# A state-space block with a 6-bit FFN on one core: a list per engine, one addition per output tile, and a mean-free output weight

**Profile.** The page is one execution under the profiler, slowest core; times in us unless marked ns, Lnnn a source line. Parts: engine busy times, 40 slices in busy tenths (PEclk is TensorE's granted clock), DMA queues, the critical chain, the costliest instruction groups (busy, mean ns, idle before and its releaser), DMA issues.

```text
span 247.7 us, 3799 instructions
## 1 busy us (share of the span) xinstructions
PE 210.5 (85%) x1252; PEld 173.6 (70%) x1252; DVE 208.8 (84%) x335; ACT 159.5 (64%) x258; POOL 178.1 (72%) x127
## 2 busy tenths in 40 slices
PE   0346998395999999999999999999999999479960
PEld 0235786153689896887898968878979678379950
DVE  3998499969869999599999998999999789945355
ACT  2695785386685645957898369678983750872540
POOL 1529567995765499966986899988869996853162
PEclk9999999979799999999999999999999999759995
DMA  7985000000000000000620200010002000200105
GB/s 230 266 258 169 1 0 3 0 1 0 0 3 0 1 3 1 0 3 0 165 91 0 85 0 0 0 67 18 3 0 85 0 3 0 85 0 33 56 0 169
DMA packets 10773, 11.12 MB, mean 45 GB/s; under 512 B 648, under 2 KB 10120, under 8 KB 10760
## 3 DMA queue, kind: packets, MB, share of 16 engines
q1 hardware_dynamic: 9488, 9.96, 12.7%
q10 hardware_dynamic: 1272, 0.99, 1.5%
HBM read 6.76 MB, written 4.19 MB: 44 GB/s over the span
## 4 chain that ended last, share of the span: by engine, by line
PE 43%; POOL 18%; issue 13%; DVE 12%; ACT 7%; DMA 3%; POOLq 1%; SPq 0%; DVEq 0%; ACTq 0%
PE slot L763 7%; PE slot L764 6%; PE slot L765 6%; POOL hy_rows L412 5%; POOL xc L404 4%; DVE xc L1004 4%; PE slot L759 4%; PE obank L857 4%; PE obank L864 4%; PE obank L856 4%; DMA rs<-L_attn_W_in 3%; POOL rs L463 2%; PE obank L763 2%; PE obank L764 2%; PE obank L765 2%
## 5 line engine op out<-in xcount | busy, mean ns | idle before, releaser
L763 PE MATMUL slot<-xn_hi,w_in_lo 128*128 128x512 f32 x128 | 53.6, 419 | 3.3 <-DVE xn_lo L993 2.0
L764 PE MATMUL slot<-xn_lo,w_in_hi 128*128 128x512 f32 x128 | 52.4, 409 | 0.0
L765 PE MATMUL slot<-xn_hi,w_in_hi 128*128 128x512 f32 x128 | 52.2, 408 | 0.0
L404 POOL TENSOR_TENSOR xc<-xc,tap 128x1021 f32<-128x1021 f32 x16 | 39.7, 2481 | 10.8 <-DVE xc L1004 10.5
L412 POOL TENSOR_TENSOR hy_rows<-hy_rows,sz 128x1024 f32<-128x1024 f32 x16 | 33.8, 2111 | 16.9 <-DVE hy_rows L1033 16.9
L1004 DVE SCALAR_TENSOR_TENSOR xc<-slot,cw,xc 128x1023 f32<-128x1023 f32 (+1 forms) x32 | 40.4, 1261 | 5.2 <-ACT tap L630 5.0
L1033 DVE TENSOR_TENSOR_SCAN hy_rows<-decay,xc 128x1024 f32<-128x1024 f32 x16 | 40.1, 2505 | 1.5 <-ACT xc L642 1.5
L763 PEld LDWEIGHTS slot<-xn_hi,w_in_lo 128*128 128x128 f32 x128 | 25.4, 198 | 11.6 <-DVE xn_lo L993 3.0
L857 PE MATMUL obank<-w_out_hi,y_hi 128*128 128x256 f32 x128 | 32.7, 287 | 0.0
L856 PE MATMUL obank<-w_out_lo,y_hi 128*128 128x256 f32 x128 | 32.6, 287 | 0.0
L765 PEld LDWEIGHTS slot<-xn_hi,w_in_hi 128*128 128x128 f32 x128 | 25.2, 197 | 6.2
(11 more groups left out here) (105 smaller groups left out, 496.3 us busy)
## 6 DMA issues: line engine op xcount, KB each, us to landing
y<-fx SPq DMA_DIRECT2D x7, 512.0 KB, 2.9
x_in<-L_attn_x SPq DMA_DIRECT2D x3, 1024.0 KB, 5.9
x_in<-L_attn_x SPq DMA_DIRECT2D x2, 512.0 KB, 4.3
rs<-L_attn_W_in SPq DMA_DIRECT2D x2, 512.0 KB, 9.5
fx<-L_attn_W_out SPq DMA_DIRECT2D x1, 512.0 KB, 12.4
y<-fx SPq DMA_DIRECT2D x2, 256.0 KB, 2.1
fx<-L_ffn_weight ACTq DMA_DIRECT2D x1, 256.0 KB, 5.3
xc<-L_attn_B_log ACTq DMA_DIRECT2D x1, 256.0 KB
```

The source lines that it names most:

```text
L404: pool.tensor_tensor(xc[:, c, TAPS - 1:], xc[:, c, TAPS - 1:], tap0[:, c % 2, 0:n], ALU.add).then_inc(conv_ready, 1)
L763: pe.matmul(dst, w_lo, m_hi, start=first, stop=False)
L764: pe.matmul(dst, w_hi, m_lo, start=False, stop=False)
L765: return pe.matmul(dst, w_hi, m_hi, start=False, stop=last)
```

**Timings so far.**

- median of 3 runs: 248.26 us (247.86 to 248.48)
- the profiled execution: 249.63 us, span 247.7 us
- TensorE matmuls: 210.5 us busy, 85%
- VectorE: 208.8 us, 84%
- GpSimd: 178.1 us, 72%
- ScalarE: 159.5 us, 64%
- mean granted TensorE clock: 0.952

**Task.**

```python
xn = layernorm(x)                                    # no gain, no offset
x_inner, z = split(xn @ W_in.T)                      # 512 + 512 columns
x_conv = silu(causal_conv4(x_inner) + conv_b)        # per channel, along the sequence
s_C = (x_conv @ W_x.T)[..., 16:]
h[t] = 0.95 * h[t-1] + x_conv[t]
y = h * (s_C @ exp(B_log).T) * silu(z)
y = y @ W_out.T
resid = xn + y
ssm = (resid - mean(resid)) * rsqrt(var(resid) + 1e-5) * ln_g + ln_b
xd, wd = fp6_blocks(xn), fp6_blocks(weight)          # blocks of 32, scale = max / 7.5
out = x + ssm + (xd @ wd.T + bias)
```

**Patch.** The loop and the common step go: each engine has a list of its operations for all four batches, and their order differs from batch to batch. W_out is made mean-free over its output columns (`centre_w_out`), so that xn + y has no mean and the sum of a row, its product and the offset of the second normalisation are gone. x and xn stand side by side in one buffer `rows`; an output tile is added onto both in place by one instruction, and the buffer of x is also what is stored. An output tile is issued in two pieces, FFN and y, and the last batch's tiles go to slots as well as to the two banks. The low part of W_in is formed by GpSimd rather than VectorE. ln_g is applied before the scale by rstd2.

```diff
-        x_in = sb("x_in", [P, XS, NT, DM])
+        rows = sb("rows", [P, XS, 2, NT, DM])
...
+        LAST_BANKS = [(None, 0), (None, 1), (1, 0), (1, 1), (2, 0), (2, 1), (None, 0), (None, 1)]
...
 # VectorE
-                dve.scalar_tensor_tensor(rs[:, t, :], x_in[:, b % XS, t, :], rstd1[:, b % XS, t:t + 1],
-                                         obank[t % 2][:, 0:DM], ALU.mult, ALU.add,
-                                         accum_out=rsum[:, t:t + 1]).then_inc(r_done, 1)
-                dve.tensor_tensor(fx[:, t, :], obank[t % 2][:, DM:2 * DM], x_in[:, b % XS, t, :],
-                                  ALU.add).then_inc(obank_free, 1)
+                both = rows[:, b % XS, :, t, :]
+                dve.tensor_tensor(both, out_bank(b, t).rearrange("p (h d) -> p h d", h=2), both,
+                                  ALU.add).then_inc(taken, 1)
+            def finish(b, i):
+                cols = groups(b)[i]
+                if b < LAST:
+                    wait(dve, norm_ready, NT * b + cols.stop)
+                    dve.tensor_tensor(x_of(b)[:, cols, :], x_of(b)[:, cols, :], xn_of(b)[:, cols, :],
+                                      ALU.add).then_inc(out_ready, 1)
+                    return
+                wait(dve, scaled_ready, group_count(b, i))
+                wait(dve, rstd2_ready, group_count(b, i))
+                for t in range(cols.start, cols.stop):
+                    ins = dve.scalar_tensor_tensor(x_of(b)[:, t, :], xn_of(b)[:, t, :], rstd2[:, t:t + 1],
+                                                   x_of(b)[:, t, :], ALU.mult, ALU.add)
+                ins.then_inc(out_ready, 1)
+            def w_out_sums():
+                dve.wait_ge(w_out_loaded, 16)
+                dve.tensor_reduce(w_out_sum[:, :], w_out_f, AX.X, ALU.add).then_inc(w_out_summed, 1)
...
 # GpSimd
-                pool.tensor_tensor(nmr2[:, cols], nmu2[:, cols], rstd2[:, cols], ALU.mult).then_inc(nmr2_ready, 1)
+            def w_in_low(h):
+                cols = slice(h * DI, (h + 1) * DI)
+                pool.wait_ge(w_in_hi_ready, h + 1)
+                pool.tensor_tensor(w_in_lo[:, :, cols], w_in_f[:, :, cols], w_in_hi[:, :, cols].bitcast(F32),
+                                   ALU.subtract).then_inc(w_in_lo_ready, 1)
+            def centre_w_out():
+                pool.wait_ge(w_out_summed, 1)
+                chain(pool.tensor_scalar(w_out_sum[:, :], w_out_sum[:, :], -1.0 / DM, None, ALU.mult))
+                pool.tensor_tensor(w_out_f, w_out_f, w_out_sum[:, :].unsqueeze(2).broadcast_to([P, NCH, DM]),
+                                   ALU.add).then_inc(w_out_centred, 1)
...
+            rstd_1(0, 0)
+            rstd_1(0, 1)
+            w_in_low(0)
+            split_bias()
+            w_in_low(1)
+            prepare_b()
+            rstd_1(1, 0)
+            place_bias()
+            conv_tap0(0, 0)
+            centre_w_out()
+            conv_tap0(0, 1)
...
 # ScalarE
-                act.activation(sq_out[:, t % 2, :], rs[:, t, :], ACT.Square, bias=rsum[:, t:t + 1], scale=-float(DM),
-                               accum_out=ssq[:, t:t + 1]).then_inc(sq_done, 1)
+                act.activation(sq_out[:, t % 2, :], xn_of(b)[:, t, :], ACT.Square,
+                               accum_out=ssq[:, t:t + 1]).then_inc(sq_done, 1)
...
+            normalise(0, 0)
+            w_in_high(0)
+            normalise(0, 1)
+            xn_high(0, 0)
+            xn_high(0, 1)
+            w_in_high(1)
+            b_exponential()
+            mask_b()
+            tap_3(0, 0)
+            tap_0(0, 0)
...
 # TensorE
-            def out_tile(b, t):
+            def out_ffn(b, t):
+                wait(pe, xd_lo_ready, 2 * b + t // HT + 1)
...
+            def out_y(b, t):
...
+            out_ffn(3, 0)
+            pe.wait_ge(taken, 24)
+            out_ffn(3, 1)
+            out_ffn(3, 2)
+            pe.wait_ge(y_ready, 16)
+            t_deq(3, 1)
+            out_ffn(3, 3)
+            out_y(3, 0)
+            out_y(3, 1)
+            out_y(3, 2)
+            out_y(3, 3)
+            pe.wait_ge(xd_lo_ready, 7)
+            out_ffn(3, 4)
+            out_ffn(3, 5)
+            out_y(3, 4)
+            out_y(3, 5)
```

More of the change, by code:

```diff
@@ L345, in _, with store @@
             for b in range(1, XS):
-                sp.dma_start(x_in[:, b, :, :], x_tiles(b, 0, NT)).then_inc(x_loaded, 16)
+                sp.dma_start(x_of(b), x_tiles(b, 0, NT)).then_inc(x_loaded, 16)
                 sp.wait_ge(x_loaded, 16 * b)
[L349 to L371, removed]
+            def store(b, i):
+                cols = groups(b)[i]
+                sp.wait_ge(out_ready, group_count(b, i))
+                sp.dma_start(out[b, cols.start * P:cols.stop * P, :].rearrange("(t p) d -> p t d", p=P),
+                             x_of(b)[:, cols, :]).then_inc(stored, 16)
+            for b in range(NB):
+                for i in range(len(groups(b))):
+                    store(b, i)
+                    if b == 0:
+                        sp.wait_ge(stored, 16 * (i + 1))
+                        sp.dma_start(x_of(XS)[:, tiles(i), :], x_tiles(XS, i * HT, HT)).then_inc(x3_loaded[i], 16)
+            sp.wait_ge(stored, 16 * (2 * NB + 1))
         @block.gpsimd
@@ new lines, in _ @@
+            gate(0, 1)
+            rstd_1(1, 1)
+            gate(0, 2)
+            dequantise(0, 0)
+            gate(0, 3)
+            dequantise(0, 1)
+            y_low(0, 0)
+            y_low(0, 1)
+            w_out_low()
+            conv_tap0(1, 0)
+            y_low(0, 2)
+            conv_tap0(1, 1)
+            rstd_1(2, 0)
+            gate(1, 0)
+            conv_tap0(1, 2)
+            conv_tap0(1, 3)
+            gate(1, 1)
+            rstd_1(2, 1)
+            gate(1, 2)
+            scale_g(0, 0)
@@ new lines, in _ @@
+            dequantise(1, 0)
+            rstd_2(0, 0)
+            dequantise(1, 1)
+            gate(1, 3)
+            y_low(1, 0)
+            y_low(1, 1)
+            conv_tap0(2, 0)
+            y_low(1, 2)
+            scale_g(0, 1)
+            conv_tap0(2, 1)
+            gate(2, 0)
+            rstd_2(0, 1)
+            conv_tap0(2, 2)
+            conv_tap0(2, 3)
+            dequantise(2, 0)
+            gate(2, 1)
+            rstd_1(3, 0)
+            gate(2, 2)
+            rstd_1(3, 1)
@@ new lines, in _ @@
+            gate(2, 3)
+            y_low(2, 0)
+            dequantise(2, 1)
+            y_low(2, 1)
+            y_low(2, 2)
+            conv_tap0(3, 0)
+            conv_tap0(3, 1)
+            rstd_2(1, 0)
+            gate(3, 0)
+            scale_g(1, 0)
+            conv_tap0(3, 2)
+            conv_tap0(3, 3)
+            gate(3, 1)
+            scale_g(1, 1)
+            gate(3, 2)
+            dequantise(3, 0)
+            rstd_2(1, 1)
+            scale_g(2, 0)
+            gate(3, 3)
@@ L535, in _ @@
+            dequantise(3, 1)
+            y_low(3, 0)
+            y_low(3, 2)
+            rstd_2(2, 0)
+            rstd_2(2, 1)
+            scale_g(2, 1)
+            scale_g(3, 0)
+            rstd_2(3, 0)
+            scale_g(3, 1)
+            rstd_2(3, 1)
+            scale_g(3, 2)
+            rstd_2(3, 2)
         @block.scalar
@@ new lines, in _ @@
+            silu_x(0, 1)
+            w_ffn_high()
+            silu_z(0, 1)
+            silu_x(0, 2)
+            w_out_high()
+            silu_x(0, 3)
+            silu_z(0, 2)
+            s_high(0)
+            normalise(1, 1)
+            silu_z(0, 3)
+            y_high(0, 0)
+            xn_high(1, 0)
+            xn_high(1, 1)
+            xd_high(0, 0)
+            y_high(0, 1)
+            y_high(0, 2)
+            y_high(0, 3)
+            tap_3(1, 0)
+            xd_high(0, 1)
+            tap_0(1, 0)
@@ new lines, in _ @@
+            tap_3(1, 1)
+            tap_0(1, 1)
+            tap_3(1, 2)
+            silu_x(1, 0)
+            tap_0(1, 2)
+            silu_z(1, 0)
+            tap_3(1, 3)
+            tap_0(1, 3)
+            normalise(2, 0)
+            square(0, 0)
+            square(0, 1)
+            square(0, 2)
+            silu_z(1, 1)
+            silu_x(1, 1)
+            silu_x(1, 2)
+            silu_x(1, 3)
+            s_high(1)
+            silu_z(1, 2)
+            square(0, 3)
+            normalise(2, 1)
@@ new lines, in _ @@
+            square(0, 4)
+            moments(0, 0)
+            silu_z(1, 3)
+            xn_high(2, 0)
+            xn_high(2, 1)
+            square(0, 5)
+            norm_2(0, 0)
+            xd_high(1, 0)
+            y_high(1, 0)
+            y_high(1, 1)
+            tap_3(2, 0)
+            tap_0(2, 0)
+            tap_3(2, 1)
+            tap_0(2, 1)
+            xd_high(1, 1)
+            square(0, 6)
+            y_high(1, 2)
+            y_high(1, 3)
+            square(0, 7)
+            silu_z(2, 0)
@@ new lines, in _ @@
+            silu_x(2, 0)
+            tap_3(2, 2)
+            tap_0(2, 2)
+            tap_3(2, 3)
+            moments(0, 1)
+            tap_0(2, 3)
```

(362 more changed lines are left out.)

699 lines of the change are left out of this document (270 added, 429 removed).

**Predicted.** TensorE was taken to bound the kernel in the middle, so only the ends and batch 0 could gain: 248.3 - 2 - 3 - 5 - 0.5 = 237.8 us, range 232 to 244.

**Outcome.** Change in run time: +2.8%.

The changed kernel takes 255.53 us (253.89 to 256.01, 4 runs) where the kernel before takes 248.26 us; the ratio is 1.0283, with a 95% interval of 1.0234 to 1.0332. The prediction was 237.8 us, in a range of 232 to 244. The profiled execution of the changed kernel took 256.01 us, with a span of 254.1 us.

What follows compares the result with a forecast made beforehand.

Steps and rivals of the forecast that it cites:

- the start: Before TensorE's first products: ScalarE's exponential, table load and mask copies lifted out, TensorE up to 4 us sooner, 2 kept.
- batch 0: Between 26 and 75 us, where TensorE idles and runs slow after gaps: an order written for this batch saves 3 us.
- the middle: From 97 to 200 us: TensorE is busy 102.85 of 103 us, so shorter VectorE work buys nothing.
- the end: From 206 us: FFN products filling TensorE's gap and using free slots save 5 us, the last chain 0.5 us.
- The rival named ahead: After gaps, late VectorE finishes and GpSimd's longer list hold TensorE to half clock: about 250 us; slower given 0.04.

**Why the prediction was wrong.**

The main cause of the 7.3 us: in the new lists VectorE instructions with both inputs in SBUF meet GpSimd instructions that read SBUF, and each waits until the other has ended. With the four large GpSimd operations (tap-0 addition, gate, dequantisation, scaling by ln_g) turned into fills of the same length, which read nothing, the changed kernel took 239.9 us instead of 255.5; with copies, which leave out the same sums but read, 253.0 us; with three fills each, which hold GpSimd longer than the copies, 248.4 us. Fills against copies is the closest comparison, 13.1 us: they began their products within 0.4 us of one another. The kernel before gained only 2.4 us by the fills (248.3 to 245.9 us, one run). The scans averaged 3.01 us in the changed kernel, 2.51 before, 2.68 with copies and 2.28 with fills. This agrees with the Trainium skill, "SBUF — State Buffer", section "Who interferes with whom": a VectorE instruction with two SBUF inputs contends with a GpSimd instruction that reads SBUF and not with one that only writes, and the loser blocks for the whole instruction.

Against the forecast's terms the traces of the two kernels miss by 5.0 us at the start, 4.9 in batch 0 and 8.1 in the middle, and are 1.1 us better at the end.

**The middle was to gain and lose nothing.** The prediction reasoned that TensorE is busy 102.85 of 103 us there, so that VectorE's shorter work buys nothing; it put no term there for the new order of VectorE and GpSimd. This is the step that failed, by 8.1 us: from the last y product of batch 0 (VectorE's product of the state with s_C exp(B_log)) to that of batch 3 the changed kernel takes 156.0 us, not 147.9. A full TensorE is a bound only as long as the others keep up, and VectorE was already at 136.5 of those 147.9 us. It came to 150.1 of 156.0, most of the rise being waiting inside its instructions; ScalarE waited 11.2 us for GpSimd's tap-0 addition (2.4 before) and 8.9 us for its gate (2.4 before); and TensorE stood idle for 6.3 us instead of 1.3. With the fills this stage took 150.2 us, with the copies 157.1: 5.8 of the 8.1 us went away with the reads. Part of the rest are 12 more matmuls that the new order has in this stage (11 fewer lie behind it). Over the whole kernel VectorE's instructions did lose 32 x 290 ns = 9.3 us by the shorter take; more than that went into stretched scans (+7.7 us), block scales (+6.9) and low parts of y (+4.1). The block scales' part did not set the pace: with the fills they were recorded as busy 9.7 us, more than in the changed kernel, and the kernel took 239.9 us.

**The start was to come up to 4 us sooner, 2 us of it kept.** In the profiled execution TensorE began its products at 23.49 us, not at 20.47: 3.0 us later. About that much is not the new order's: the FFN weight landed 8.1 us after its issue where it took 5.2 to 5.4 us in six of the other seven traces. VectorE waited 1.56 us for it, and its later instructions then met GpSimd's second subtraction differently (the one just ahead of the last low part of xn took 2.48 us, against 0.68 to 1.15). With the same lists and a weight in time (the runs with fills, copies and three fills) the products began at 20.07, 20.50 and 19.76 us. So the order itself brought 0 to 0.7 us and not 2. Lifting the exponential off ScalarE's list did free the second high part of xn (its rounding began at 17.12 us against 18.11 even in the late execution), but VectorE now had the FFN weight ahead of batch 0's second mean and variance, and its 0.43 us rounding took 2.70 us against GpSimd's subtraction for the low part of W_in, newly put there (12.84 to 15.19 us). With the low part back on VectorE and the mean and variance first, TensorE started at 19.05 us and the kernel still took 253.6 us.

**Batch 0 was to save 3 us more.** It lost 1.9: from TensorE's first product to VectorE's last y product of the batch 46.3 us went by, against 44.3 before. With the fills it was 42.1 us, with the copies 47.0, so the reads took more in this batch than the term was to give. Two of its scans took 4.01 and 4.02 us in the changed kernel.

**The end was to save 5.5 us.** In size this term held: the stretch behind the last y product is 6.6 us shorter (28.4 us against 35.0), and TensorE's mean clock in it is 0.94 instead of 0.76. What of it is the FFN products issued ahead of the wait, and what the extra slots, no run separates. Even so the low parts of y of the last batch waited: GpSimd's two took 5.92 us where 4.93 were taken before.

**The rival named ahead** was about 250 us, by finishes queued late on VectorE and a longer GpSimd list that hold TensorE back and drop its clock. The direction is right, and that a longer hold of GpSimd costs is right too (8.5 us for a third fill). But with the same lists and queues and GpSimd's reads gone, the kernel is 8.4 us faster than the one before; and the mean clock did not fall: 0.962 to 0.967 in the runs of the changed kernel, 0.952 to 0.971 in those of the kernel before. The mutual waiting was in neither forecast.

The operations themselves do not make the loss. The in-place take, the mean-free W_out and the shared buffer, in the old order and with W_in's low part on VectorE, the last batch's two banks and the late ln_g as before, took 248.43 us, ratio 0.9995 (0.9966 to 1.0023). The three items put back with the order are not the cause either: the kernel with fills had them in their new form and took 239.9 us. That shorter VectorE work bought nothing there is what the prediction had said of the middle.

What stays open: the share of each pair of instructions in the loss. The fills took the reads out of four operations at once, and GpSimd's low parts of y and the power of the variance kept theirs. The kernel with fills and the kernel before with fills were run once each.

**What to carry to other kernels.**

Before a schedule is costed by the durations of a profile, look at the least, the median and the longest of each group: a scan with 2.26 us at least and 4.02 at most carries waiting that belongs to its neighbour on the other engine. The VectorE instructions with one operand in PSUM (taps, y products, takes) were never stretched here: at most 1.28, 1.23 and 0.69 us in the changed kernel. An order that lets GpSimd's reads fall beside these and not beside scans is the thing to try; no run here tried it. A list that looks shorter on each engine alone can be longer on both. To learn whether such waiting sets the pace, replace GpSimd's work by fills of the same length and compare with copies. Before two traces are compared, look where the first product of each begins: here one of them began 3 us late behind a transfer that landed late, which no edit had made.

**What the runs showed of the hardware.**

A short VectorE instruction is not short next to GpSimd. The 32-wide block scale, 0.16 us alone, took up to 2.20 us in the changed kernel beside a subtraction on GpSimd, and the next VectorE instruction started only when it was over (73.65 + 2.20; the next at 75.77). Beside a fill its record is long as well, but VectorE goes on. With three fills:

```profile
177.30 1.00 DVE L1246 TENSOR_SCALAR s<-amax 128x32 f32<-128x32 f32 x1
177.38 1.28 DVE L1272 SCALAR_TENSOR_TENSOR xc<-slot,cw,xc 128x1023 f32<-128x1023 f32 x1
```

A fill ran from 177.32 us for 0.95 us, so the block scale ends with it; the tap behind it started 0.08 us after the block scale and took its usual time. The scans of the same run, with two inputs in SBUF, took 2.27 to 2.29 us throughout and so never waited for a fill. The Trainium skill, "SBUF — State Buffer", section "Who interferes with whom", has copies, casts and `tensor_scalar` able to enter modes that use both port pairs of VectorE and so contend with GpSimd, the second to issue being blocked. For `tensor_scalar` against a fill this run agrees in that its record ends with the fill's, but the block did not hold the instruction behind it.

A fill of 1024 columns on GpSimd takes 0.95 us, a copy 1.04 us, a product of two 1.99 us, each alone (the products in the changed kernel, the others in the kernels with fills and copies).
